# A fused attention and mixture-of-experts layer: a rank step, three small loads, table steps and one matmul put elsewhere

## The chip, the cores and the metric

The kernel runs on one core of one Trainium2 chip. The metric is the device time of one execution in microseconds (us); a lower number is better. One execution was also taken by the hardware profiler, and the rows below come from its trace. Times in a row are counted from the first instruction of that execution.

## The reference

The input x has 8 sequences of 512 tokens with 256 features. All sizes that matter follow from the reference, cut to its core:

```python
x = x + attn(layernorm(x))      # 16 heads of 64, causal mask, softmax over 512 keys, output product W_O
x = x + ffn(layernorm(x))       # 8 experts, the 2 best by gate for each token

gates = softmax(xt @ gate_w)                # xt: layernorm of x, flat over 4096 tokens
topk_g, topk_i = top_k(gates, 2)
tok_w = topk_g.sum(-1)
sel = one_hot_any(topk_i)
h = gelu(xt @ w1[e] + b1[e])                # 256 -> 128, exact gelu
y = h @ w2[e] + b2[e]                       # 128 -> 256
out = einsum('end,ne,n->nd', y, sel, tok_w)
```

## The kernel before, in words

Sequences are called batches here (b = 0 to 7), and each has 16 heads (h = 0 to 15), so there are 128 heads in all, done strictly one after another. Two heads are a pair; pair number p of the whole kernel runs from 0 to 63. Every engine has its own instruction list, written out by hand as loops over b and h, and the engines meet only at semaphores (`wait_ge` and `then_inc`). An engine does its list in order, so a step that waits holds up all that stands behind it.

Products are made in single precision with split operands: a high part, rounded to the fast format, and a low part, the rest. ScalarE (ACT) copies a result out of PSUM as the high part (`k_hi`, `q_hi`, `xnt_hi`), then VectorE (DVE) subtracts to get the low part (`k_lo` L914, `q_lo` L924, `xnt_lo` L907). `k_lo` and `q_lo` take two instructions each. After `k_lo`, SyncE (SP) copies K to the other half of the partitions with two DMAs (`duplicate`, L362), which the scores of that pair need.

TensorE (PE) does, for each head: scores (L1376), eight transposes of the previous head's probabilities and two more later (L1390), the product with V for the previous pair (L1408), a unit of other work for the batch into `aux_bank` (V products, output products, transposes for the next batch), and the K or Q product of a coming pair into `kq_bank` (L1323). `aux_bank` is one PSUM bank that all those units share; each waits in `wait_aux` until the one before it was taken out of the bank.

DVE does, for each head: in the first instructions it adds a finished output unit to x (L963) and takes the low part of the V product (`z_part`, L956) where there is one; then mask and maximum of the scores (L935, four tiles), the low part of K or Q for a coming pair, other small steps, and the reciprocals of the row sums (`invert`, L944), for which it waits for ACT's exponentials (L671). GpSimd (POOL) then divides the probabilities by those sums in place (L544), before PE transposes them.

While batch b does attention, batch b-1 has its second normalisation and gate logits, and batch b-2 (for b-2 up to 5, so in b = 2 to 7) has its routing: at h = 1 DVE selects two experts a token; at h = 2 PE makes running counts of the chosen tokens (`places`, L1428 to L1431) in `aux_bank`; DVE turns them into ranks and takes over the new running totals (`take_places`, L1057 and L1060), which frees the bank; then `slots` (L1067 to L1072) makes row indices from them. The next unit of PE in `aux_bank`, in the same head 2, is the output product of the batch before (`o1`, 24 matmuls). Batches 6 and 7 go through all experts at the end instead.

In the last batch (b = 7) the attention weights are no longer needed, and expert weights take their place: W1 is loaded at h = 9 and split at h = 10 to 12 (ACT high parts L631, POOL low parts L571), W2 is loaded after W1's low parts are made (L428), and split at h = 13 and 14 (ACT L631, POOL L578). After the last low part POOL clears a buffer (L609); then SP loads b2, and then W1 once more (L449), which ACT waits for before it goes on to the last copy of the last head. Also in b = 7, DVE makes the tables of the grouped expert blocks in eight parts, `block_tables(0)` to `(7)`, spread over heads by `TABLES_IN`, each part at the end of DVE's list for its head, after `invert`. They are chains of small instructions (31 columns in most), each waiting for the one before. At h = 11 of b = 7 DVE does `normalise_moe(6)` (L900, four instructions) behind the tables, since both use the buffer `xn`; in every other batch it does so after `invert` of h = 11 too.

After the 128 heads come 31 grouped blocks of 256 rows, and then the dense experts of batches 6 and 7, and the stores.

Idle products exist: `keep_busy` (L1437) multiplies the mask by the identity into a bank that nobody reads. Before, it is called with 5 and with 2 at the start of the kernel.

On SP's list near the start stand: `duplicate(0)`, the load of W_O, two loads of the bias b1 in 4-byte pieces (L373), the load of the gate weights (L376), `duplicate(1)`; then the loop over pairs from 2 on, with `duplicate(pair)` and the load of batch `pair`'s tokens. The biases and gate weights are waited for by ACT at h = 7 of batch 0.

Of the kernel before, what the change touches and what calls it, by code (L numbers as in the profile page):

```python
# [31 lines left out]
def build_layer(nc, x, wq_t, wk_t, wv_t, wo_t, gate_w, w1, b1_t, w2, b2, out):  # L32
    NB, SEQ, D = x.shape
    F = wq_t.shape[1]
    NE, _, CAP = w1.shape
    DH = 64
    NH = F // DH
# [8 lines left out]
    NS = NSPARSE  # L46
# [14 lines left out]
    PLACES_AT, LOGITS_IN = 2, 14  # L61
# [70 lines left out]
    with ExitStack() as ctx:  # L132
# [19 lines left out]
        mask = sb("mask", [P, SEQ])  # L152
        ident = sb("ident", [P, P])
# [94 lines left out]
        kq_bank = bank("kq_bank")  # L248
        aux_bank = bank("aux_bank")
        sc_bank = [bank(f"sc_bank{i}") for i in range(3)]  # L250
# [64 lines left out]
        PIECES_AT = {6: 1, 7: 1, 8: 2, 9: 1, 10: 1, 11: 1, 12: 2, 13: 2, 14: 1}  # L315
        FIRST_RESULT_AT = {10: (0, 1), 11: (2, 3)}

        TABLES_IN = {6: (0, 1), 7: (2,), 8: (3,), 9: (4,), 10: (5,), 11: (6, 7)}

        W1_HI_IN, W2_HI_IN = {10: 0, 11: 1}, {13: 0, 14: 1}  # L320
        W1_LO_IN, W2_LO_IN = {11: (0, 1), 12: (2, 3)}, {13: (0, 1), 14: (2, 3)}
# [27 lines left out]
        def _(sp):  # L349
# [7 lines left out]
            def duplicate(pair):  # L357

                sp.wait_ge(kq_lo, 2 * pair + 1)
                need(sp, d_dup, 32 * pair)  # L360
                for head, (src, dst) in enumerate(((0, 64), (64, 0))):
                    sp.dma_start(k_dup[dst:dst + 64, pair % 2, head, :, :].bitcast(F32),  # L362
                                 k_dup[src:src + 64, pair % 2, head, :, :].bitcast(F32)).then_inc(d_dup, 16)
# [3 lines left out]
            for c in range(2):  # L367
                sp.dma_start(w_raw[3][:, c, :].rearrange("p (g d) -> p g d", g=NG // 2),
                             wo_t[c * (F // 2):(c + 1) * (F // 2), :].rearrange("(g p) d -> p g d", p=P))\
                  .then_inc(d_w[3], 16)  # L370
            for e in (0, 4):
                first = weight_slot(e)
                sp.dma_start(b1_sb[:, first:first + 13:4].unsqueeze(2), b1_t[:, e:e + 4].unsqueeze(2),  # L373
                             allow_slow_non_contiguous=True)\
                  .then_inc(d_small, 16)
            sp.dma_start(gate_raw[:, :, :], gate_w.rearrange("(c p) e -> p c e", p=P)).then_inc(d_small, 16)  # L376
            duplicate(1)

            def load_tokens(b):
                sp.dma_start(x_tiles(b, 0, NT).rearrange("p (t d) -> p t d", t=NT),  # L380
# [24 lines left out]
                                 allow_slow_non_contiguous=True).then_inc(d_pad, 16)  # L405

            for pair in range(2, NPAIR * NB - 5):
                duplicate(pair)
                if pair < NB:
                    load_tokens(pair)  # L410
                elif pair < NB + NE - 1:
                    no_expert(pair - NB)
# [437 lines left out]
        def _(dve):  # L850
# [306 lines left out]
            for b in range(NB):  # L1157
                for h in range(NH):
                    head, p = b * NH + h, h // 2
                    pair = b * NPAIR + p  # L1160
                    for unit in units_before(b, h):
                        if unit[0] in ("o0", "o1"):
                            add_output(unit)
                        if unit in split_at and not (unit[0] == "mxt" and unit[2] == 0):
                            xnt_lo(unit)
                    if h % 2 == 0 and pair >= 2:
                        z_part(pair - 2)
                    if head == 0:
                        k_lo(1)
                        q_lo(1)  # L1170
                    mask_and_max(head)
                    for unit in units_before(b, h):
                        if unit[0] == "mxt" and unit[2] == 0:
                            xnt_lo(unit)
                    if pair + 1 < NPAIR * NB and head > 1:
                        (k_lo if h % 2 == 0 else q_lo)(pair + 1)
                    if h == LOGITS_IN and b > 0:
                        take_logits(b - 1)
                    if h == PLACES_AT and 0 <= b - 2 < NS:
                        take_places(b - 2)  # L1180
                        slots(b - 2)
                        if b - 2 == NS - 1:
                            dve.tensor_copy(tab_end, base[:, :]).then_inc(tab_step, 1)
                    if h == 1 and 0 <= b - 2 < NS:
                        select(b - 2, 0)
                    invert(head, not divides_on_pool(b, h))
                    if h == 1 and 0 <= b - 2 < NS:
                        select(b - 2, 1)
                    if h == LOGITS_IN and b > 0:
                        route_head(b - 1)  # L1190
                    if h == 3 and b < NB - 1:
                        if b < 2:
                            dve.wait_ge((d_x1, d_x)[b], (16, 16 * (NB - 2))[b])
                        stats(b + 1)
                    if h == 6 and b < NB - 1:
                        normalise(b + 1)
                    if h == 9 and b > 0:
                        stats_moe(b - 1)
                    if h == 11 and b > 0 and b < NB - 1:
                        normalise_moe(b - 1)  # L1200
                    if h == 9 and b == 0:
                        constants()
                    if 0 <= b - 2 < NS:
                        if h == 0:
                            gates(b - 2)
                            compare(b - 2)
                        if h == 2:
                            token_weights(b - 2)
                    if b == 0 and h == 8:
                        weight_lo(gate_raw[:, :, :], gates_w[:, :, 0, :], gates_w[:, :, 1, :], gates_hi, 1, gates_lo)  # L1210
                    if b == NB - 1 and h in TABLES_IN:
                        for part in TABLES_IN[h]:
                            block_tables(part)
                    if b == NB - 1 and h == 11:
                        normalise_moe(b - 1)
# [102 lines left out]
        def _(pe):  # L1318
# [112 lines left out]
                last = pe.matmul(place_part[:, 0, :], earlier[:, :], sel[:, 0, :], start=True, stop=True)  # L1431
                last.then_inc(aux_ready, 1)

            def keep_busy(count):

                for _ in range(count):
                    pe.matmul(sc_bank[0][:, :], ident[:, :], mask[:, :], start=True, stop=True)  # L1437

            pe.wait_ge(const_set, 8)
            keep_busy(5)  # L1440
# [13 lines left out]
            for b in range(NB):  # L1454
                for h in range(NH):
                    head, p = b * NH + h, h // 2
                    pair = b * NPAIR + p
                    scores(head)
                    if head == 0:

                        pe.wait_ge(kq_lo, 4)
                        for t in range(1, NT):
                            need(pe, aux_free, t + 1 if t > 1 else 0)
                            v_product(("v0", 0, t), start_bank[t % 2])
                    if head > 0:
                        transposes(head - 1, (0, 1))
                    if h % 2 == 1 and pair > 0:
                        head_outputs(pair - 1, (1, 2, 3))
                    for unit in units_of(b, h):
                        if not runs_first(unit, h):  # L1470
                            continue
                        wait_aux(unit)
                        if unit[0] == "logits":
                            logits(unit[1])
                        elif unit[0] == "places":
                            places(unit[1])
                        else:
                            v_product(unit)
                    if head > 0:
                        transposes(head - 1, (2,))  # L1480
                    if h % 2 == 0 and pair > 0:
                        head_outputs(pair - 1, (0,))
                    for unit in units_of(b, h):
                        if unit[0] == "xnt":
                            pe.wait_ge(xn_ready, unit[1] + 1)
                            wait_aux(unit)
                            xnt_unit(unit[2])
                        if unit[0] == "mxt":
                            pe.wait_ge(xm_ready, unit[1] + 1)
                            wait_aux(unit)  # L1490
                            xnt_unit(unit[2])
                        if unit[0] in ("o0", "o1"):
                            pe.wait_ge(vo_lo, 2)
                            wait_aux(unit)
                            output_unit(unit)
                        if unit[0] == "v0" and not runs_first(unit, h):
                            wait_aux(unit)
                            v_product(unit)
                    if h % 2 == 0 and 0 < head and pair + 1 < NPAIR * NB:
                        k_or_q(pair + 1, wq, 1)  # L1500
                    if h % 2 == 1 and pair + 2 < NPAIR * NB:
                        k_or_q(pair + 2, wk, 0)
# [154 lines left out]
```

## Time and profile before

| | before |
|---|---|
| runs, us | 1045.46, 1045.5, 1047.04 |
| median, us | 1045.5 |
| profiled execution, us | 1045.51 |
| span of its instructions, us | 1043.8 |
| PE busy | 1010.4 us, 97% |
| DVE busy | 713.6 us, 68% |
| ACT busy | 775.8 us, 74% |
| POOL busy | 415.9 us, 40% |
| mean granted TensorE clock | 0.998 |

The profiled execution's own time is 1.7 us longer than the span, which begins at the first instruction and ends at the last. Busy time is the time in which an engine had an instruction running. PE's matmuls overlap and their ends are modelled, so busy time of PE can cover short stalls. The chain of work that ended last, followed back from the end, runs through PE for 84% of the span.

### The profile page before, as it was taken

The numbers are of one execution on the slowest core, as the hardware profiler recorded it, in microseconds if no ns is written. First come the engines' busy times: TensorE is split into PE (matmuls) and PEld (weight loads), VectorE is DVE, ScalarE is ACT, GpSimd is POOL, SyncE is SP. The second block draws the span as 40 slices with busy tenths as digits, with TensorE's granted clock in tenths as the row PEclk, the third lists the DMA queues.
The fourth block names the chain that finished last, engine by engine and source line by source line (L and its number), as shares of the span: only waits on it lengthen the run. The fifth ranks groups of instructions, "written<-read, shape, count | busy, mean of one in ns | idle before, by whom it ended". The sixth has DMA issues, their size and how long they took to land.

```text
span 1043.8 us, 19722 instructions
## 1 busy us (share of the span) xinstructions
PE 1010.4 (97%) x6346; PEld 802.3 (77%) x6346; DVE 713.6 (68%) x2213; ACT 775.8 (74%) x1991; POOL 415.9 (40%) x688
## 2 busy tenths in 40 slices
PE   8899999999999999999999999999999999899998
PEld 4678777777777777777777777777687777699987
DVE  6766656767677767667676767676766678577647
ACT  5886878777787768786878788777878687756653
POOL 3332333323632254234533363336323444557730
PEclk9999999999999999999999999999999999999999
DMA  7133222211220121111211121111111432568556
GB/s 231 52 82 82 71 62 61 62 41 41 72 52 23 40 72 51 41 41 46 65 33 42 41 82 42 41 41 59 44 41 41 122 83 71 144 157 215 159 222 232
DMA packets 58677, 83.55 MB, mean 80 GB/s; under 512 B 19152, under 2 KB 45328, under 8 KB 57808
## 3 DMA queue, kind: packets, MB, share of 16 engines
q1 hardware_dynamic: 53296, 67.82, 24.8%
q0 software_dynamic: 5280, 14.47, 3.8%
q8 instruction: 52, 0.85, 0.3%
q14 instruction: 49, 0.40, 0.1%
HBM read 26.06 MB, written 22.62 MB: 47 GB/s over the span
## 4 chain that ended last, share of the span: by engine, by line
PE 84%; DVE 6%; ACT 4%; issue 2%; POOL 1%; DMA 1%; SPq 0%; DVEq 0%; ACTq 0%
PE aux_bank L1323 17%; PE kq_bank L1323 17%; PE sc_bank L1376 13%; PE z_bank L1408 13%; PE pt_bank L1390 11%; DVE s_sb L935 2%; PE pt_bank L1533 2%; ACT pt_sb L683 2%; PE sc_bank L1606 2%; PE kq_bank L1520 1%; PE sc_bank L1520 1%; PE sc_bank L1511 1%; DVE q_stk L924 1%; PE aux_bank L1419 1%; PE aux_bank L1352 1%
## 5 line engine op out<-in xcount | busy, mean ns | idle before, releaser
L544 POOL TENSOR_SCALAR s_sb<-s_sb,row_inv 128x512 f32<-128x512 f32 x504 | 261.3, 535 | 509.5 <-DVE row_inv L944 507.8
L671 ACT ACTIVATE s_sb<-s_sb,neg_max 128x512 f32<-128x512 f32 (+3 forms) x512 | 282.2, 555 | 12.9 <-DVE neg_max L935 6.7
L935 DVE CUSTOM_DVE_ANT_0 s_sb<-sc_bank,mask 128x512 f32<-128x512 f32 (+3 forms) x512 | 220.3, 486 | 79.0 <-PE sc_bank L1376 78.5
L683 ACT ACTIVATE pt_sb<-pt_bank 128x512 f32<-128x512 f32 (+1 forms) x384 | 198.7, 518 | 51.1 <-PE pt_bank L1390 49.7
L1323 PE MATMUL kq_bank<-xnT,w_split 128*128 128x512 f32 x756 | 204.2, 405 | 3.1 <-DVE k_dup L914 2.0
L1390 PE MATMUL pt_bank<-ident,s_sb 128*128 128x128 f32 x1280 | 188.0, 278 | 14.8 <-ACT pt_sb L683 11.0
L1376 PEld LDWEIGHTS sc_bank<-k_dup,q_stk 128*128 128x128 f32 x1024 | 171.9, 189 | 23.8 <-issue 1.0
L1376 PE MATMUL sc_bank<-k_dup,q_stk 128*128 128x512 f32 (+3 forms) x1024 | 177.9, 316 | 0.4 <-DMA k_dup<-k_dup 0.4
L1323 PEld LDWEIGHTS kq_bank<-xnT,w_split 128*128 128x128 f32 x756 | 133.0, 188 | 51.3 <-issue 13.0
L1408 PE MATMUL z_bank<-pt_sb,v_sb 128*64 128x512 f32 (+3 forms) x1024 | 166.2, 445 | 1.1 <-ACT pt_sb L683 0.6
L1390 PEld LDWEIGHTS pt_bank<-ident,s_sb 128*128 128x128 f32 x1280 | 139.7, 141 | 34.8 <-issue 23.3
L664 ACT ACTIVATE q_stk<-kq_bank 64x512 fp32r<-64x512 f32 x124 | 73.5, 593 | 78.6 <-PE kq_bank L1323 77.9
L944 DVE RECIPROCAL row_inv<-row_sum 128x2 f32<-128x2 f32 x256 | 41.2, 165 | 106.3 <-ACT s_sb L671 102.5
L1408 PEld LDWEIGHTS z_bank<-pt_sb,v_sb 128*64 128x64 f32 x1024 | 62.0, 136 | 55.6 <-issue 44.8
L1323 PEld LDWEIGHTS aux_bank<-w_split,zT 128*128 128x128 f32 x744 | 90.0, 188 | 17.4 <-issue 17.3
L1323 PE MATMUL aux_bank<-w_split,xnT 128*128 128x512 f32 x372 | 102.1, 409 | 0.0
L1323 PE MATMUL aux_bank<-w_split,zT 128*128 128x256 f32 x744 | 95.7, 284 | 4.9 <-issue 4.9
L671 ACT ACTIVATION_READ_ACCUMULATOR s_sb<-s_sb,neg_max 128x1 f32 x512 | 98.3, 192 | 0.0
L914 DVE TENSOR_TENSOR k_dup<-kq_bank,k_dup 64x512 fp32r<-64x512 f32 x128 | 87.8, 686 | 2.1 <-ACT k_dup L657 1.3
L924 DVE TENSOR_TENSOR q_stk<-kq_bank,q_stk 64x512 fp32r<-64x512 f32 x124 | 85.4, 689 | 2.8
L657 ACT ACTIVATE k_dup<-kq_bank 64x512 fp32r<-64x512 f32 x128 | 75.9, 593 | 13.1 <-PE kq_bank L1323 11.7
L1323 PEld LDWEIGHTS aux_bank<-w_split,xnT 128*128 128x128 f32 x372 | 65.3, 188 | 21.8 <-issue 5.8
(212 smaller groups left out, 1074.4 us busy)
## 6 DMA issues: line engine op xcount, KB each, us to landing
k_dup<-k_dup SPq DMA_DIRECT2D x128, 256.0 KB
xnT<-grouped_x SPq DMA_DIRECT2D x31, 256.0 KB
x_sb<-x SPq DMA_DIRECT2D x8, 512.0 KB, 5.1
grouped_x<-mask SPq DMA_DIRECT2D x15, 257.0 KB, 3.5
y<-x_sb SPq DMA_DIRECT2D x7, 512.0 KB, 3.8
v_sb<-token_y SPq DMA_DIRECT2D x3, 1024.0 KB, 7.0
v_sb<-w SPq DMA_DIRECT2D x8, 256.0 KB, 3.7
w_split<-token_y SPq DMA_DIRECT2D x2, 1024.0 KB, 11.7
```

Of the source, the lines that this page charges most:

```text
L544: last = pool.tensor_scalar(s, s, row_inv[:, head % 2, t:t + 1], 1.0, ALU.mult, ALU.mult)
L657: last = act.activation(k_dup[r, pair % 2, head, 0, :], kq_bank[r, :], ACT.Copy)
L664: last = act.activation(q_stk[r, pair % 2, head, :], q_bank[pair][r, :], ACT.Copy)
L671: act.activation(s, s, ACT.Exp, bias=neg_max[:, head % 2, t:t + 1], scale=-1.0, accum_out=row_sum[:, head % 2, t:t + 1]).then_inc(exp_done, 1)
L683: act.activation(pt_sb[:, pair % 2, head % 2, at:at + width], pt_bank[n % 2][:, 0:width], ACT.Copy)\
L914: last = dve.tensor_tensor(k_dup[r, pair % 2, head, 1, :], kq_bank[r, :], k_dup[r, pair % 2, head, 0, :].bitcast(F32), ALU.subtract)
L924: last = dve.tensor_tensor(q_stk[o, pair % 2, head, :], q_bank[pair][r, :], q_stk[r, pair % 2, head, :].bitcast(F32), ALU.subtract)
L935: dve.tensor_tensor_reduce(out=s_sb[:, head % 2, S_AT[t]:S_AT[t] + n], in0=sc_bank[unit][:, at:at + n], in1=mask[:, SEQ - n:SEQ], scale=-S ...
L1323: last = pe.matmul(out_ap, s, v, start=(n == 0), stop=(n == len(terms) - 1))
L1376: last = pe.matmul(sc_bank[unit][:, at:at + n], q_stk[:, pair % 2, head % 2, t * P:(t + 1) * P], k_dup[:, pair % 2, head % 2, part, 0:n], ...
L1390: last = pe.transpose(pt_bank[n % 2][:, at:at + P], s_sb[:, head % 2, col:col + P], ident[:, :])
L1408: last = pe.matmul(z_bank[64 * head:64 * head + 64, j * P:SEQ], v_sb[:, j, f:f + DH], pt_sb[:, pair % 2, head, PT_AT[j]:PT_AT[j] + n], sta ...
```

## The change

The four edits:

1. On DVE at h = 2 of batches 2 to 7, `take_places` now stands before `k_lo` of the next pair; `slots` stays behind `k_lo`.
2. On SP, `duplicate(1)` and `duplicate(2)` now stand before the loads of biases and gate weights.
3. In batch 7, table part 4 goes from h = 9 to h = 8, part 5 from h = 10 to h = 9, and parts 6 and 7 from h = 11 to h = 10.
4. On PE, at head 126 (h = 14 of batch 7), one idle product is made into `kq_bank`, between the scores of head 126 and the transposes of head 125. One call makes two matmul instructions.

```diff
-        TABLES_IN = {6: (0, 1), 7: (2,), 8: (3,), 9: (4,), 10: (5,), 11: (6, 7)}
+        TABLES_IN = {6: (0, 1), 7: (2,), 8: (3, 4), 9: (5,), 10: (6, 7)}
...
+            duplicate(1)
+            duplicate(2)
             for e in (0, 4):
                 first = weight_slot(e)
                 sp.dma_start(b1_sb[:, first:first + 13:4].unsqueeze(2), b1_t[:, e:e + 4].unsqueeze(2),
                              allow_slow_non_contiguous=True)\
                   .then_inc(d_small, 16)
             sp.dma_start(gate_raw[:, :, :], gate_w.rearrange("(c p) e -> p c e", p=P)).then_inc(d_small, 16)
-            duplicate(1)
...
             for pair in range(2, NPAIR * NB - 5):
-                duplicate(pair)
+                if pair > 2:
+                    duplicate(pair)
...
+                    if h == PLACES_AT and 0 <= b - 2 < NS:
+                        take_places(b - 2)
                     if pair + 1 < NPAIR * NB and head > 1:
                         (k_lo if h % 2 == 0 else q_lo)(pair + 1)
                     if h == LOGITS_IN and b > 0:
                         take_logits(b - 1)
                     if h == PLACES_AT and 0 <= b - 2 < NS:
-                        take_places(b - 2)
                         slots(b - 2)
...
-            def keep_busy(count):
+            def keep_busy(count, bank=sc_bank[0]):
 
                 for _ in range(count):
-                    pe.matmul(sc_bank[0][:, :], ident[:, :], mask[:, :], start=True, stop=True)
+                    pe.matmul(bank[:, :], ident[:, :], mask[:, :], start=True, stop=True)
...
+                    if head == NH * NB - 2:
+
+                        keep_busy(1, kq_bank)
                     if head > 0:
                         transposes(head - 1, (0, 1))
```

## Rows read from the trace of the kernel before

**Rows 1.** Waits: engine, line, releaser: us in total, times, longest us.

```profile
PE aux_bank L1323 <- issue: 4.9, 6, 0.8
PE sc_bank L1376 <- DMA k_dup<-k_dup: 0.4, 1, 0.4
```

**Rows 2.** Timeline, batch 3, head 2: start, length in us, engine, line, operation.

```profile
252.62 0.25 PE L1431 MATMUL aux_bank<-sel,earlier 128*128 128x8 f32 x1
...
253.32 1.39 DVE L914 TENSOR_TENSOR k_dup<-kq_bank,k_dup 64x512 fp32r<-64x512 f32 x2
...
254.96 0.16 DVE L1060 TENSOR_TENSOR base<-base,aux_bank 128x8 f32<-128x8 f32 x1
...
255.23 3.08 PE L1323 MATMUL aux_bank<-w_split,zT 128*128 128x256 f32 x24 [0.82 <-issue]
...
256.49 2.05 POOL L544 TENSOR_SCALAR s_sb<-s_sb,row_inv 128x512 f32<-128x512 f32 x4 [5.66 <-DVE row_inv L944]
...
258.14 1.56 PE L1323 MATMUL kq_bank<-xnT,w_split 128*128 128x512 f32 x6
```

**Rows 3.** Timeline of DVE, batch 7, heads 9 to 12 (mask of head 9 first).

```profile
857.24 0.69 DVE L935 CUSTOM_DVE_ANT_0 s_sb<-sc_bank,mask 128x512 f32<-128x512 f32 x1 [0.57 <-PE sc_bank L1376]
...
863.19 0.38 DVE L1124 TENSOR_REDUCE xn<-xn 128x31 f32<-128x248 f32 x1
...
863.83 0.18 DVE L1126 TENSOR_SCALAR xn<-xn 128x31 f32<-128x31 f32 x1
...
868.26 0.44 DVE L1128 SCALAR_TENSOR_TENSOR xn<-xn 128x31 f32<-128x31 f32 x1
...
869.75 0.32 DVE L1131 CAST tab_int<-xn 128x31 int32<-128x31 f32 x1
...
875.23 0.13 DVE L1133 TENSOR_SCALAR xn<-counts 128x1 f32<-128x1 f32 x1
...
876.59 1.24 DVE L1138 SCALAR_TENSOR_TENSOR xn<-xn 128x31 f32<-128x31 f32 x1
877.87 1.18 DVE L1139 CAST counts<-xn 128x31 int32<-128x31 f32 x1
879.08 1.38 DVE L900 TENSOR_SCALAR xn<-x_sb,mv_moe,rstd_moe 128x256 f32<-128x256 f32 x4
...
881.71 0.68 DVE L935 CUSTOM_DVE_ANT_0 s_sb<-sc_bank,mask 128x512 f32<-128x512 f32 x1
```

**Rows 4.** Timeline of PE, batch 7: K product of head 9, two products of head 12.

```profile
860.45 1.66 PE L1323 MATMUL kq_bank<-xnT,w_split 128*128 128x512 f32 x6
...
881.93 1.08 PE L1408 MATMUL z_bank<-pt_sb,v_sb 128*64 128x512 f32 x4 [0.52 <-DVE zT L956]
...
884.79 1.67 PE L1323 MATMUL kq_bank<-xnT,w_split 128*128 128x512 f32 x6 [1.19 <-DVE k_dup L914]
```

**Rows 5.** Timeline, DVE in batch 1, POOL and ACT in batch 7.

```profile
207.41 1.80 DVE L900 TENSOR_SCALAR xn<-x_sb,mv_moe,rstd_moe 128x256 f32<-128x256 f32 x4
...
876.46 2.55 POOL L571 TENSOR_TENSOR w_split<-v_sb,w_split 128x512 fp32r<-128x512 f32 x2
...
892.38 1.06 ACT L631 ACTIVATE w_split<-v_sb 128x1024 fp32r<-128x1024 f32 x1 [0.66 <-DMA v_sb<-w]
```

**Rows 6.** The chain that ended last, near its step at 905 us: start, length, what.

```profile
905.61 2.27 DMA v_sb<-w
```

**Rows 7.** Timeline of PE: idle products at the start; transposes of head 125.

```profile
10.47 1.88 PE L1437 MATMUL sc_bank<-mask,ident 128*128 128x512 f32 x4
...
893.21 1.09 PE L1390 MATMUL pt_bank<-ident,s_sb 128*128 128x128 f32 x8 [0.86 <-POOL s_sb L544]
```

**Rows 8.** Stretches: us, busy time by engine, PEclk (granted clock), DMA share, GB/s.

```profile
898.00:900.00 2.00, 2.00 (x8) 1.79 (x7) 1.02 (x4) 1.87 (x6) 1.73 (x5) 0.50 0.56 121
```

**Rows 9.** Timeline of SP's queue near the start.

```profile
20.57 1.20 SPq L373 DMA_DIRECT2D b_sb<-b_t  x2
...
23.26 17.74 SPq L362 DMA_DIRECT2D k_dup<-k_dup  x4
```

## The prediction

> **What bounds the kernel now.** I read the page's busy shares first, then the waits of each engine, then the timeline of one ordinary head 2 and of the last batch, and last the chain that ended last. The page has PE busy for 97% of the span, and the chain runs through PE for 84%: through the 128 heads nearly all time is PE work, so a DVE, POOL or DMA step costs only where PE stands still for it. The reader should therefore look for PE's own idle rows. Two places touch this change. The waits of PE list 4.9 us in 6 places of 0.8 us before an `aux_bank` product, put down to "issue" because no single releaser was found [rows 1]; there are also six batches (2 to 7) with a rank step. And in batch 7 PE waits twice in head 12, both times for DVE [rows 4].
>
> **Edit 1, ranks ahead of K's low part.** The timeline of head 2 of batch 3 shows what "issue" is. The counts are in the bank at 252.87 (252.62 + 0.25). DVE is then still at the mask, and at 253.32 it goes on to `k_lo`, 1.39 us, and only then to `take_places`, whose second instruction ends at 255.12; PE's output product, which needs the bank, begins at 255.23 after 0.82 us idle [rows 2]. With the ranks first, they start at 253.32. The two instructions run from about 254.72 to 255.12 in this trace, so 0.4 us: the bank is free at about 253.75. PE would want it at 255.23 - 0.82 = 254.41, so 0.65 us are to spare and the whole 0.82 us goes. Six times, by the row that groups them: 4.9 us.
>
> What is put back: `k_lo` ends 0.4 us later, at about 255.15. PE's Q product needs it, and that would start at 258.14 - 0.82 = 257.3 [rows 2], 2.2 us later, so it costs nothing; the duplication DMA behind `k_lo` is for head 4, two heads on, and is covered too. DVE's total work in the head is the same, so `slots`, `invert` and POOL's division keep their absolute times (division ends 258.54). PE transposes this head only after its Q product (258.14 + 1.56, less 0.82, is 258.9) and the next scores, so that too is in time. Without that cover each 0.1 us would cost 0.6 us over the six batches. Both ends for this edit: it can give no more than 4.9, and, if the next waits took half of it, 2.5. I take 4.9.
>
> **Edit 3, tables a head sooner.** Before, at h = 11 of batch 7, DVE works on parts 6 and 7 from 875.23 to 879.08 (3.85 us), then `normalise_moe`, then an addition and `z_part`, and reaches the mask of head 12 (head 124 of 128) at 881.71 [rows 3]. PE pays 0.52 + 1.19 = 1.71 us [rows 4]. And behind PE's wait hangs the longer chain: `invert` of that head, POOL's division and its low parts of W1, the load of W2 that waits for them, and ACT, which stands 0.66 us for that load before its copy at 892.38 [rows 5].
>
> Gain: with the tables gone from h = 11, `normalise_moe` starts at about 875.3, right behind `invert`, while POOL is dividing. In batch 1 the same four instructions there took 1.80 us against 1.38 alone [rows 3, 5]; the last may also meet POOL's W1 step, which begins at 876.46 and takes 1.28 for each of its two instructions [rows 5], so I put their end at 878.0 instead of 880.46. The addition and `z_part` then end in time for scores that PE finished by about 879.1, and the mask moves from 881.71 to about 879.4, 2.3 us sooner. Both waits of PE go (1.71). The division of that head, the low parts and the W2 load come about 2.2 us sooner (a little less than the mask, since ACT's exponentials then queue behind its own copy), so W2 has landed at about 890.2, while ACT is free at 892.38 - 0.66 - 1.71 = 890.0. The tail thus moves by 2.2 us; from there all steps follow one from another as before.
>
> Cost: the steps come earlier and must fit there.
> - Part 4 at h = 8: three instructions, 863.19 to about 864.04, so 0.85 us [rows 3]. DVE stood idle 0.57 before the mask of head 9, so the mask is 0.3 late. If POOL's division of that head holds up two of the three, as much as 0.65. The low part of Q in head 9 then comes late by as much, and PE's K product at 860.45 [rows 4] follows it with no room. I take 0.4.
> - Part 5 at h = 9 takes the place of part 4. Before it ran from 868.26 to 870.07, 1.8 us for four instructions, beside a division [rows 3]; at h = 9 it stands behind the statistics, when POOL has finished dividing, and four such instructions alone should need about 0.85 us, by the 0.18 of the last one of part 4 plus the gap. So nothing changes there. If it took 1.8 us, `z_part` would be 1.0 us late and PE would lose up to 1.0.
> - Parts 6 and 7 at h = 10 in place of part 5: six instructions. Their 3.85 us before was for the most part two that took 1.24 and 1.18 [rows 3]. Beside one division and then a quiet POOL I expect 2.3 us, 0.5 more than part 5 had, inside the room before the next mask. At the full 3.85 the mask of head 11 would be 1.6 late and PE would lose about 0.9 at the last transposes of head 10.
>
> Sum of edit 3: 2.2 - 0.4 = 1.8 us gained. Ends: 2.2 with no cost; 2.2 - 0.65 - 1.0 - 0.9 = -0.35, a small loss.
>
> The two long table instructions are a row worth reading twice: each begins inside a POOL instruction of the W1 step and ends as that one ends (876.46 + 1.28 = 877.74 beside 877.83) [rows 3, 5]. The Trainium skill, "SBUF — State Buffer", section "Who interferes with whom", has a rule for it: DVE and GpSimd share a port pair, held for a whole instruction, and the other "fully blocks". This trace agrees. The rule speaks for moving the tables and against what moves into their place: `normalise_moe` would be the one to block, which is the first rival.
>
> **Edit 2, biases behind the third duplication.** The three loads fill SP's queue from 20.57 to 23.26 [rows 9], so `duplicate(1)` can go 1.3 us sooner (K's low part is ready at 21.9). Nobody gains: the only wait of PE for a duplication is one of 0.4 us, for pair 0 [rows 1], which was issued before the biases, and DVE is busy behind it. The loads now go out at about 41 us; ACT wants them at head 7. Token loads behind them go 2.7 us later and are wanted a batch later. Bounds 0.4 gained and 0.4 lost; I take 0.
>
> **Edit 4, the idle product.** Two matmul instructions; four took 1.88 us at full clock at the start [rows 7], so about 0.9 us. They stand where PE waits for the division of head 125, 0.86 us by the modelled end and some 0.25 more by the starts [rows 7]. So the cost is 0; if that wait were gone, 0.9. What it may give: granted clock is 0.50 at 898 to 900 us [rows 8], the lower level of 1.2 GHz, after PE had idled 1.71, 0.86 and 0.4 us in the stretch before. With less idle time the clock may stay at 2.4 GHz, and the last scores and transposes would be some 0.7 us quicker. But ACT's last copy, and with it PE's last V product, waits for the second W1 load, in the chain at 905.61 to 907.88 [rows 6]. That load hangs on POOL's W2 step, which does not use those matmuls. So 0.
>
> **Sum.** 1045.51 - 4.9 - 1.8 = 1038.8 us. The profiled execution agrees with the median of the runs (1045.5), so this is also the forecast of the median. Own range: 1038.2 to 1039.6.
>
> **Rivals.**
> A. `normalise_moe` is blocked by both instructions of POOL's W1 step. It would end at about 879.4 (876.46 + 2.55 and its own last 0.35), the mask of head 12 at 880.6, and of the 2.2 us only 1.1 would be left, less 0.4: 1045.51 - 4.9 - 0.7 = 1039.9. For: the two long rows. Against: three of four instructions should be through before 876.9. If the tables also stretch as bounded above, edit 3 gives nothing: 1040.6.
> B. The low clock does not go but shifts: with PE through sooner it falls later, in the blocks, where PE is never free. The 2 us at half speed of [rows 8] lose 1.0, and for the time on both sides of them that the low clock also takes I put 0.7: 1038.8 + 1.7 = 1040.5. For: it did fall once. Against: less idle time before.
> C. The clock stays up and the copy was not held by the load alone: 1038.8 - 0.7 = 1038.1.
> D. Half of edit 1 is taken by the next wait: 1038.8 + 2.4 = 1041.2. Against: 2.2 us of room for `k_lo`.
> E. Slower than before. Place: DVE's wait for PE's counts, which now stands ahead of `k_lo`. If the counts came late, DVE would idle there and `k_lo`, then the Q product, be late. Price: each us beyond the 2.2 of room, six times. It passes 6.7 us of gain when the counts come 3.3 us after the mask; in the trace they are 0.45 us before its end. Or DVE's order does not do what it says and the gap stays: 1043.7.
>
> **Chances.** Forecast 0.62, A 0.15, B 0.06, C 0.08, D 0.04, E with the gap that stays 0.05, of which 0.02 slower. About 0.2% (2.1 us) is what a measurement of this kernel can tell from no change. Only E falls outside that gain: faster 0.94, within 0.04, slower 0.02. Range 1037.3 to 1041.0: C below with the noise of a run, A, B and most of D above.
>
> **What would show it.** The six `aux_bank` waits gone from PE's list, L1060 before L914 in head 2; PE's waits in head 12 of batch 7 gone; the mask there about 2.3 us sooner against its scores; L1138 and L1139 near 0.2 to 0.4 us; L900 beside POOL's L571, whose length tells A; granted clock near 898 us; and the second W1 load still the releaser of ACT's last copy. The prediction is wrong if head 2 shows a new wait of PE, or heads 8 to 11 of batch 7 lose more than 1 us.

## The result and the profile after

Times are medians in us; a ratio is the changed kernel over the kernel before on the same chip, with its 95% interval.

| | before | after | ratio |
|---|---|---|---|
| runs | 1045.66 | 1039.78 | 0.9936 [0.9919, 0.9954] |
| profiled execution | 1045.5 | 1040.0 | |
| its span | 1043.8 | 1038.3 | |

Forecast was 1038.8 with a range of 1037.3 to 1041.0. The ratio means 6.7 us less (4.8 to 8.5), the medians differ by 5.9, the two spans by 5.5. One of the four runs of after took 1037.61 at a mean granted clock of 1.0; the other three took 1039.55 to 1040.06 at 0.997. That difference of about 2 us is as large as what edit 3 was forecast to give (1.8).

The waits of PE in the kernel after (engine, line, releaser: us, times, longest) no longer hold an `aux_bank` entry put down to "issue" [rows 1]. The three waits for `k_dup` stand in before too (two in batch 0, one in head 8 of batch 7), none of them in a head 2. The line numbers of after are two or three higher than before.

```profile
PE pt_bank L1393 <- ACT pt_sb L685: 10.6, 29, 0.9
...
PE kq_bank L1326 <- DVE k_dup L916: 0.9, 3, 0.4
...
PE kq_bank L1326 <- DVE xnT L909: 0.6, 1, 0.6
...
PE kq_bank L1326 <- DVE q_stk L926: 0.3, 1, 0.3
```

The timeline of DVE in batch 3, head 2, after (start, length, engine, line, operation). The ranks now stand ahead of `k_lo`, and the bank is free at 255.59:

```profile
255.21 0.18 DVE L1059 TENSOR_TENSOR logit<-aux_bank,base 128x32 f32<-128x32 f32 x1
255.43 0.16 DVE L1062 TENSOR_TENSOR base<-base,aux_bank 128x8 f32<-128x8 f32 x1
255.51 1.38 DVE L916 TENSOR_TENSOR k_dup<-kq_bank,k_dup 64x512 fp32r<-64x512 f32 x2
```

And PE's in the same head. The output product begins at 256.22 with no bracket behind it, where before it had 0.82 of idle [rows 2], and the next product has none either:

```profile
255.21 1.08 PE L1411 MATMUL z_bank<-pt_sb,v_sb 128*64 128x512 f32 x4
256.22 3.10 PE L1326 MATMUL aux_bank<-w_split,zT 128*128 128x256 f32 x24
259.16 1.08 PE L1326 MATMUL kq_bank<-xnT,w_split 128*128 128x512 f32 x4
```

The timeline of DVE in batch 7 after, heads 9 to 12, against [rows 3]:

```profile
853.77 0.18 DVE L1128 TENSOR_SCALAR xn<-xn 128x31 f32<-128x31 f32 x1
853.98 0.69 DVE L937 CUSTOM_DVE_ANT_0 s_sb<-sc_bank,mask 128x512 f32<-128x512 f32 x1
...
859.93 0.16 DVE L1130 SCALAR_TENSOR_TENSOR xn<-xn 128x31 f32<-128x31 f32 x1
...
860.58 0.18 DVE L1133 CAST tab_int<-xn 128x31 int32<-128x31 f32 x1
...
865.01 0.13 DVE L1135 TENSOR_SCALAR xn<-counts 128x1 f32<-128x1 f32 x1
...
866.53 0.33 DVE L1140 SCALAR_TENSOR_TENSOR xn<-xn 128x31 f32<-128x31 f32 x1
866.90 0.18 DVE L1141 CAST counts<-xn 128x31 int32<-128x31 f32 x1
...
872.03 2.77 DVE L902 TENSOR_SCALAR xn<-x_sb,mv_moe,rstd_moe 128x256 f32<-128x256 f32 x4
876.04 0.68 DVE L937 CUSTOM_DVE_ANT_0 s_sb<-sc_bank,mask 128x512 f32<-128x512 f32 x1
```

And PE's there, against [rows 4, 7]. One small wait has come, before the K product of head 9; both waits of head 12 have gone; the idle product fills the gap before the transposes of head 125.

```profile
857.19 1.68 PE L1326 MATMUL kq_bank<-xnT,w_split 128*128 128x512 f32 x6 [0.34 <-DVE q_stk L926]
...
878.12 1.08 PE L1411 MATMUL z_bank<-pt_sb,v_sb 128*64 128x512 f32 x4
...
879.54 1.63 PE L1326 MATMUL kq_bank<-xnT,w_split 128*128 128x512 f32 x6
...
886.91 1.07 PE L1440 MATMUL kq_bank<-mask,ident 128*128 128x512 f32 x2
887.94 1.09 PE L1393 MATMUL pt_bank<-ident,s_sb 128*128 128x128 f32 x8
```

**Where the time went.** Each head has one first mask instruction (128x512, L935 before, L937 after), so its start is a clock along the whole kernel. Start before less start after, in us:

| batch, head | lead of after | step since the row above |
|---|---|---|
| 0, 0 | -0.42 | first load of x landed at 5.20, not 4.79 |
| 0, 3 | -1.88 | -1.46, low clock at 39 to 43 |
| 2, 3 | -1.0 | +0.88, first rank step |
| 6, 3 | 2.52 | +3.5, four more of them |
| 7, 3 | 3.68 | +1.16, the sixth, and 0.26 in batch 6 behind head 3 |
| 7, 9 | 3.26 | -0.42, part 4 of the tables |
| 7, 12 (head 124) | 5.67 | +2.41, tables gone from h = 11 |
| head 127 | 5.77 | +0.10 |
| output product in the tail | 5.62 | -0.15 |

The steps of the forecast are all there. What isn't in it stands in the first two rows: 1.88 us lost before the first rank step. (The 0.26 in batch 6 is no edit's either: profiles without edit 1 show 0.02 to 0.39 at the same place.) The windows of after (us, busy by engine, granted clock, DMA share, GB/s) show it, where before has 1.00 in each of the three:

```profile
38.00:40.00 2.00, 1.66 (x10) 0.81 (x9) 1.99 (x10) 1.84 (x6) 0.00 (x0) 0.80 0.01 4
40.00:42.00 2.00, 2.00 (x6) 0.76 (x3) 0.68 (x3) 1.68 (x7) 1.35 (x3) 0.50 0.30 66
42.00:44.00 2.00, 2.00 (x9) 1.58 (x9) 0.00 (x0) 0.51 (x1) 0.72 (x2) 0.85 0.93 198
```

Near the end the low clock is still there, for about as long as before [rows 8] (the 898 to 900 stretch at 0.50), though the idle product was meant to work against it. The first two rows are windows of after; the other two, in the next fence, are its ACT copy and its chain, against [rows 5, 6]:

```profile
892.00:894.00 2.00, 2.00 (x7) 1.48 (x6) 0.80 (x4) 2.00 (x7) 1.86 (x4) 0.63 0.61 143
894.00:896.00 2.00, 2.00 (x12) 2.00 (x11) 1.47 (x8) 1.42 (x4) 1.83 (x3) 0.52 0.76 211
```

```profile
886.82 1.06 ACT L633 ACTIVATE w_split<-v_sb 128x1024 fp32r<-128x1024 f32 x1 [0.39 <-DMA v_sb<-w]
...
900.05 2.21 DMA v_sb<-w
```

Both came 5.56 us sooner (892.38 and 905.61 before), which is the lead at head 126 (5.55): the tail moved as one piece.

### The profile page after: what moved, and what is told of

It reads as the page before. It is cut to its first block, busy times and chain, and to the rows that moved or that the text cites. A ratio compares the mean times of both kernels' runs of the same rounds, so it can differ in the third digit from the quotient of the medians.

```text
span 1038.3 us, 19726 instructions
## 1 busy us (share of the span) xinstructions
PE 1013.2 (98%) x6348; PEld 803.5 (77%) x6348; DVE 711.9 (69%) x2213; ACT 776.0 (75%) x1991; POOL 416.6 (40%) x688
## 4 chain that ended last, share of the span: by engine, by line
PE 84%; DVE 6%; ACT 5%; issue 1%; POOL 1%; DMA 1%; SPq 0%; DVEq 0%; ACTq 0%; POOLq 0%
PE aux_bank L1326 16%; PE kq_bank L1326 16%; PE sc_bank L1379 13%; PE z_bank L1411 13%; PE pt_bank L1393 11%; ACT pt_sb L685 2%; PE pt_bank L1539 2%; DVE s_sb L937 2%; ACT s_sb L673 2%; PE sc_bank L1612 2%; PE kq_bank L1526 1%; PE sc_bank L1526 1%; PE sc_bank L1517 1%; DVE q_stk L926 1%; PE aux_bank L1422 1%
## 5 line engine op out<-in xcount | busy, mean ns | idle before, releaser
L937 DVE CUSTOM_DVE_ANT_0 s_sb<-sc_bank,mask 128x512 f32<-128x512 f32 (+3 forms) x512 | 220.2, 486 | 78.2 <-PE sc_bank L1379 77.6
```

What stands on the lines that cost most here:

```text
L937: dve.tensor_tensor_reduce(out=s_sb[:, head % 2, S_AT[t]:S_AT[t] + n], in0=sc_bank[unit][:, at:at + n], in1=mask[:, SEQ - n:SEQ], scale=-S ...
```

## The experiments

Two theories went in. The forecast's: two local gains, edits 1 and 3, that add up, and two edits that cost nothing. The rival: part of the result is the clock and not the edits, either because an edit brings the low clock about (edit 2 changes what runs near 41 us; edit 4 stands before the late one) or because it falls by chance. "Lead" below is the table's number, against the profile of before.

### One edit at a time, on one chip

The edits are hunks of the diff shown above: the moved `take_places(b - 2)`; the line `TABLES_IN`; the `duplicate` lines; `keep_busy(1, kq_bank)`.

> Edit 1 alone (ranks ahead of K's low part). Theory 1, each edit is worth what its own stretch shows: 5.3 us faster than the kernel before (0.88 us in each of six batches, as the masks of heads 3, 35, 51, 67, 83, 99 and 115 shift between the two traces), so near 1040.2. Theory 2, part of the gain is taken back at the start by what came with it (the masks of batch 0 come 1.9 us later in the changed kernel's trace): 3.4 us. An extra low clock near 40 us in this kernel too would speak for chance.

Measured 1042.45, ratio 0.9966 [0.9952, 0.9979]. The profile has a lead of 0.9 more per batch and 5.35 at batch 7, head 3, the whole of edit 1. The medians differ by only 3.5, the number of theory 2, but its place is not: at head 3 of batch 0 the lead is -0.01, so nothing was lost at the start of this trace. The runs fall in two groups: 1040.5 to 1041.3 at a mean clock of 0.997 to 0.998, and 1043.7 to 1044.3 at 0.993. In the profiled one the low clock near the end lasts over 6 us, and the lead falls from 5.20 at head 126 to 3.41 at head 127 and 4.50 at the output product: some 0.7 us are lost for good. This execution is one of the quicker group; what cost the other group 3 us no trace shows.

```profile
890.00:892.00 2.00, 2.00 (x13) 2.00 (x13) 1.68 (x9) 1.32 (x5) 0.81 (x1) 0.61 0.47 79
892.00:894.00 2.00, 2.00 (x8) 0.67 (x7) 0.74 (x5) 2.00 (x8) 1.33 (x3) 0.50 0.59 151
894.00:896.00 2.00, 2.00 (x6) 1.21 (x5) 0.00 (x0) 0.66 (x1) 1.98 (x4) 0.50 0.79 224
896.00:898.00 2.00, 2.00 (x14) 1.96 (x12) 1.82 (x8) 1.02 (x3) 1.51 (x3) 0.68 0.45 130
```

> Edit 3 alone (table parts a head sooner). Theory 1: 1.9 us faster, all of it between head 9 of batch 7 and the second W1 load: head 9's mask 0.4 us late, head 12's 2.4 us sooner. Theory 2, the table steps only give when PE's other waits are gone too: no change within 0.5 us.

Measured 1045.31, ratio 0.9992 [0.9982, 1.0001]. In its profile the lead changes by -0.43 at head 9 and by +2.48 at head 124, 2.0 in all above what it was at head 7 of batch 6, still so at the output product. So edit 3 does its work in this trace, and the median does not show it. The trace too has the early low clock, and lost 1.4 us to it; whether the other runs lost theirs in the same way isn't shown. It has no edit 2, so edit 2 isn't needed for that.

```profile
38.00:40.00 2.00, 1.66 (x9) 0.50 (x6) 1.99 (x8) 2.00 (x6) 0.00 (x0) 0.71 0.01 4
40.00:42.00 2.00, 2.00 (x7) 1.00 (x4) 0.35 (x3) 1.34 (x6) 1.68 (x3) 0.50 0.47 98
```

> Edit 2 alone (biases and gate weights behind the third duplication). Theory 1: no effect, within 0.3 us of before; if a low clock appears near 40 us in some runs, the same happens to the kernel before. Theory 2: this edit brings the low clock near 40 us, and with it 1.4 us: 1.4 slower in most runs.

Measured 1046.97, ratio 1.0005 [0.9996, 1.0014], and a lead of 0.0 to 0.1 as far as head 125: nothing there, as forecast, though the medians differ by 1.05. The profiled execution then lost 1.4 us at head 126, where the W2 load landed late (ACT waited 2.12 us for it, against 0.66 in [rows 5]), and 0.7 more to a low clock at 897 to 904 (the lead is -2.11 at the output product).

> Edit 4 alone (one idle product at head 126). Theory 1: no effect on the time, within 0.3 us, since PE waits there for the division; the low clock at 898 to 901 us may go or move, and the time does not follow, since the second W1 load holds ACT's last copy. Theory 2, the low clock goes and the time with it: 0.7 faster. Theory 3, the product is in the way: up to 0.9 slower.

Measured 1047.81, ratio 1.0019 [1.001, 1.0028]: slower, where nothing was expected. PE's timeline shows no loss at the product, since the transposes behind it start at 893.16 (893.21 before) [rows 7]; the loss is behind them, where PE waits 1.96 for DVE, whose input is behind ACT's copy, and that copy for the W2 load:

```profile
892.13 1.07 PE L1437 MATMUL kq_bank<-mask,ident 128*128 128x512 f32 x2
893.16 1.09 PE L1390 MATMUL pt_bank<-ident,s_sb 128*128 128x128 f32 x8
896.21 1.95 PE L1419 MATMUL aux_bank<-gates_w,xnT 128*128 128x16 f32 x16 [1.96 <-DVE xnT L907]
```

```profile
893.88 1.06 ACT L631 ACTIVATE w_split<-v_sb 128x1024 fp32r<-128x1024 f32 x1 [2.23 <-DMA v_sb<-w]
```

The load's last part was issued at 889.55 here and at 889.60 before, and landed 4.31 us after that here and 2.75 before, so it is the transfer that was slow. The same late load stood in the profile without the product (edit 2 alone: issued at 889.51, 4.24 us), so it comes without the product too. By the medians of the four, -3.5, -0.6, +1.1 and +1.9, the sum would be -1.1; the change measured as a whole gives five to seven times that. Those medians don't add up, and the traces show one reason: each execution has its own share of low clock and late loads. The steps of the leads do add up: 5.35 + 2.0 and nothing twice, or 7.35, against the 7.1 of all four below.

### The whole, and the whole without one edit

These four ran on a second chip.

> The changed kernel itself, as the measure for the other three on the same chip. Theory 1 (edits 1 and 3 add up, the rest is chance): 7.2 us faster than before where both have no extra low clock and an equally quick W2 load, and in the median 5 to 7 faster. With the medians of the four edits alone (3.5 + 0.6 - 1.1 - 1.9 faster, so 1.1) it would be near 1 us faster: that is theory 2, that the edits cost each other what they give.

Measured 1038.68 (1038.27 to 1039.65), ratio 0.993 [0.9917, 0.9943], or 7.3 us less (6.0 to 8.7). The profile has no early low clock: a lead of 5.37 at batch 7, head 3, 4.94 at head 9, 7.36 at head 124, 7.08 at the output product, and a span of 1036.8, 7.0 less than before. That is the change without the chance at its start.

> Edits 1, 2 and 3, without the idle product at head 126. Theory 1 (the product is hidden in PE's wait for the division): equal to all four within 0.5 us. Theory 2 (the product costs what it cost alone, 1 to 2 us): 1 to 2 us faster than all four. Theory 3 (it keeps the clock up): slower than all four by 0.5 to 1, with a lower mean clock.

Measured 1039.86, ratio 0.9938 [0.9925, 0.995]; span 1036.9. The low clock is at 890 to 893, in the same place and as long as with the product. By this profile the product neither costs nor gives: the spans differ by 0.1. The medians don't say so. This one is 1.2 above that of all four, more than theory 1 allows, but the two intervals overlap, and the mean clocks of the runs (0.997 to 1.0 in both) are not lower without the product, as theory 3 wants.

> Edits 1, 3 and 4, with the biases where they were. Theory 1 (the duplications' place on SP's list matters to nobody): equal to all four within 0.5 us. Theory 2 (it brings the low clock near 40 us): 1 us faster than all four in the median, with fewer runs at the lower mean clock.

Measured 1039.58, ratio 0.9942 [0.9926, 0.9957]; span 1036.5. The median is 0.9 above all four, not 1 us below, so theory 2 fails; the intervals overlap, and one of the six runs took 1043.39 at a mean clock of 0.993. The profile has no low clock at all, which by chance is the test of rival C. Head 127 is reached with a lead of 7.51, 0.8 more than in the profile of all four. Then ACT waits the longer for the second W1 load, first in all four, then here:

```profile
900.98 0.42 ACT L774 ACTIVATE s_sb<-v_sb 128x256 f32 x1 [1.05 <-DMA v_sb<-w]
```

```profile
901.08 0.42 ACT L772 ACTIVATE s_sb<-v_sb 128x256 f32 x1 [1.17 <-DMA v_sb<-w]
```

and at the output product the lead is 6.98 against 7.08. So a low clock of some 3 us at 890 to 893 costs nothing there, because this load sets the end, as the forecast said of edit 4.

> The changed kernel and two idle products more, at head 2 of batch 0, where PE waits 1.7 us for the normalised probabilities of head 1; they are written to the bank of the V product, which is free then. Theory 1 (the low clock near 40 us follows PE's idle time there, and comes by chance): it does not come any more, and the median is 0.7 to 1.4 us better than that of all four, while the best runs are equal. Theory 2 (the products are in the way): up to 0.3 us slower in the best runs.

```
+                    if head == 2:
+                        pe.wait_ge(aux_free, aux_at["v0", 0, NT - 1] + 1)
+                        keep_busy(2, z_bank)
                     if head > 0:
                         transposes(head - 1, (0, 1))
```

Measured 1038.53 (1037.89 to 1038.94), ratio 0.9927 [0.9914, 0.994]; span 1036.1, clock 1.0 throughout. Its median is the lowest of all, but 0.15 us from all four is less than the runs scatter, and theory 1 wanted 0.7 to 1.4. All four had no early low clock in its own profile, so there may have been little to gain.

### The product, the clock and POOL's lock taken further

> Edit 4 alone once more, on whichever chip comes. It was 2 us slower in the first job, yet taking it out of all four gave nothing. Theory 1 (its trace then had a slow W2 load, 1.4 us longer, which the product cannot cause): this time within 0.5 us of before, at a quick load. Theory 2 (the product costs by itself when heads 11 and 12 are as before): again 1 to 2 us slower.

Measured 1047.3, ratio 1.0012 [1.0002, 1.0021]. The median is again above that of before, by 0.7. The profile says otherwise: this time the W2 load was in time (ACT waited 0.76), the clock stayed at 1.0, and the lead is within 0.2 of 0 to head 125, 0.12 at head 126, 0.04 at the output product. Runs of it reach 1049 at mean clocks of 0.994 to 0.995; which stretches were slow in them, no trace shows.

> The changed kernel with three idle products at head 126 in place of one: six matmul instructions, 0.43 us each, 2.6 us. PE's wait there has room for about 1.1. Theory 1 (the one product is hidden, and the price beyond the room is paid by the transposes of head 125 only): these begin 1.5 us later; ACT's last step before the masks of head 126 has 0.7 us of room, so 0.7 to 1 us slower than all four. Theory 2 (PE is not on the path there at all): no change.

The edit is `keep_busy(3, kq_bank)` in place of 1. Measured 1039.67, ratio 0.9939 [0.9927, 0.9952]; 1.0 us above all four, on another chip. The six matmul instructions no longer fit the gap:

```profile
885.10 2.79 PE L1440 MATMUL kq_bank<-mask,ident 128*128 128x512 f32 x6
887.73 1.04 PE L1393 MATMUL pt_bank<-ident,s_sb 128*128 128x128 f32 x8
```

The transposes came at 887.73 here and at 886.24 with one product, 1.5 us later as expected. But that isn't what made this execution slower. ACT's first exponentials of head 126 began at 888.86 against 888.71, and its copy behind the second W1 load at 901.05 against 900.98: most of the 1.5 us was gone by then. The lead at the output product is 6.10 against 7.08, and this last us is lost behind that copy. The low clock, which was not removed, stood at 900 to 904 here and at 890 to 893 with one product, and PE's last V product, which nothing holds any more, took 4.07 us in one piece, starting at 900.15. At full clock its two parts took 1.08 and 1.52, with a wait of 0.78 between them, from 899.86 on. Here, then with one product:

```profile
900.15 4.07 PE L1411 MATMUL z_bank<-pt_sb,v_sb 128*64 128x512 f32 x16
```

```profile
901.72 1.52 PE L1411 MATMUL z_bank<-pt_sb,v_sb 128*64 128x384 f32 x12 [0.78 <-ACT pt_sb L685]
```

So the 1.0 us that theory 1 forecast came out, in the trace for another reason: the place of the low clock. What the two further products cost by themselves at that copy is 0.07 us, or 0.2 counting that this execution was 0.12 ahead at head 124.

> The changed kernel, but POOL makes all four low parts of W1 at h = 12, none at h = 11. Theory 1 (normalise_moe at h = 11 took 2.77 us in place of 1.80 because its fourth instruction stood behind POOL's W1 step): it takes 1.8 us, and the mask of head 124 comes up to 1.0 us sooner; but the W2 load waits for POOL's four W1 steps, 2.5 us longer, so the whole is 1.5 to 2.5 us slower than all four. Theory 2 (something else slows it): it takes 2.7 us still.

```
-        W1_LO_IN, W2_LO_IN = {11: (0, 1), 12: (2, 3)}, {13: (0, 1), 14: (2, 3)}
+        W1_LO_IN, W2_LO_IN = {12: (0, 1, 2, 3)}, {13: (0, 1), 14: (2, 3)}
```

Measured 1043.32, ratio 0.997 [0.996, 0.9981]. `normalise_moe` now runs beside the division alone:

```profile
871.80 1.80 DVE L902 TENSOR_SCALAR xn<-x_sb,mv_moe,rstd_moe 128x256 f32<-128x256 f32 x4
875.72 0.69 DVE L937 CUSTOM_DVE_ANT_0 s_sb<-sc_bank,mask 128x512 f32<-128x512 f32 x1 [0.58 <-PE sc_bank L1379]
```

That is 1.80, just as in batch 1 [rows 5], against 2.77 in after. The 0.97 are what POOL's first W1 instruction cost DVE. Hardly any of it reached PE: DVE now waits 0.58 for PE's scores, and the lead grows by 2.57 from head 9 to head 124, against 2.41. And POOL pays it back: with four low parts at h = 12 the W2 load goes out late, and ACT waits 3.14 us for it, so the lead falls to 3.01 at head 126. By the ratios this kernel is 4.2 us slower than all four, not the 1.5 to 2.5 of theory 1. The profiles show 4.8 at the output product: 2.8 lost between heads 124 and 126 with that load, 1.4 already there at head 124, the early low clock, and 0.6 by a longer low clock near the end.

> The kernel before with two idle products at head 2 of batch 0, in PE's 1.7 us wait. Theory 1 (the low clock near 40 us comes by chance after that wait, in the kernel before too, and costs 1.4 us): no low clock there, the runs near 1047 get rarer, the best are as before, and the median is 0.3 to 0.8 us better. Theory 2 (the low clock there belongs to the changed kernel): no change in either.

The kernel before with the same two products at head 2. Measured 1045.84 (1045.04 to 1046.85), ratio 0.9995 [0.9986, 1.0004]. No early low clock in its profile. Its longest run is 1046.85; of the 26 runs of before beside it, 12 took 1046.96 or more. The median is 0.7 lower, inside theory 1's range, but the interval of the ratio holds 1. That fits with the early low clock being what made them long; only one trace stands behind it, and the cause isn't shown.

## Why the prediction was right, and where it wasn't

**Edit 1.** Right, and mis-sized by a little: forecast 6 times 0.82, or 4.9; measured 0.88 per batch, 5.3 in all (5.35 with this edit alone, 5.37 with all four). The step was read from the bracket of PE's row, which counts from a modelled end. By starts alone the trace gives the measured size: before, the output product began 1.90 behind the V product ahead of it (the first row below, to 255.23 in [rows 2]); after, 1.01 behind (255.21 to 256.22). That is 0.89.

```profile
253.33 1.08 PE L1408 MATMUL z_bank<-pt_sb,v_sb 128*64 128x512 f32 x4
```

Rival D did not occur: nothing took half of it. Nor E: the two rank instructions began at 255.21 as the mask ended, with no wait for the counts (in the bank at 254.76).

**Edit 3, the gain.** Forecast: `normalise_moe` 2.7 us long, the mask of head 124 moved by 2.3, the chain behind it by 2.2. Measured: 2.77; 2.41 from head 9 on; and the W2 copy 2.30 from there (5.56 less 3.26). Rival A needed both of POOL's W1 instructions to block DVE. Only one did: the fourth instruction of `normalise_moe` began at 873.43 and ended at 874.80, and the POOL row of after (in the fence) has its two W1 instructions from 873.33, the first ending at 874.65. The addition and `z_part` that follow on DVE took their usual 0.69 each beside the second.

```profile
873.33 2.63 POOL L573 TENSOR_TENSOR w_split<-v_sb,w_split 128x512 fp32r<-128x512 f32 x2
```

The Trainium skill, "SBUF — State Buffer", section "Who interferes with whom", says of a DVE instruction in a mode that takes both port pairs that whoever of DVE and GpSimd issues first has the shared pair for the whole instruction and the other "fully blocks". These runs agree: 2.77 with a W1 instruction in the way, 1.80 without.

**Edit 3, the cost.** Forecast 0.4 at head 9, measured 0.42 or 0.43 in all eight profiles of kernels with this edit. Part 5 took 0.83 (0.85 forecast), parts 6 and 7 took 2.07 (2.3), with L1138 and L1139, the 1.24 and 1.18 of [rows 3], now 0.33 and 0.18 as L1140 and L1141. Net 1.9 to 2.0 against 1.8.

**Edit 2.** Nothing, as forecast: alone, a lead of 0.0 to 0.1 up to head 125.

**Edit 4.** The product took 1.07 and not 0.9, still inside the gap. That it neither costs nor gives is what the traces show; the medians of the product alone, 1.9 and 0.7 above before, say something else, which stays open. Rival C's premise failed twice over: the clock did not stay up for the product, and where it stayed up without being asked, PE's output product came no sooner (a lead of 6.98 against 7.08). Rival B, a low clock in the blocks, didn't come either, though the early one at head 2 of batch 0 is its like in another place. The price of 1.7 us that rival B was given was near: a low clock cost 1.4 at 39 us, and about 1.0 over the last V product with three idle products.

**The sum.** 1038.8 forecast, 1039.78 measured: the term that was missing is neither an edit nor a rival but the state of the clock at 39 to 43 us, 1.46 us in this profile, with 0.42 of a later first load. Against the terms (5.3 + 1.9 = 7.2) the profile without these shows 7.0. The prediction took [rows 8] to be the one place where the clock falls, since the trace of before shows just that one, and had no term for places where it could fall. The range held the time by luck in this part: the room above the forecast had been left for rivals that didn't come.

**Left open.** Why the product alone measured 1.0012 and 1.0019 times before in two sets of runs, both intervals above 1, while its traces show a clean fit and leaving it out of all four gains nothing. In one of the two traces the W2 load was late; whether that is more frequent with the product, two traces can't tell. Also what decides whether the clock falls near 39 us, and whether two early products really prevent it.

## What to carry to other kernels

A wait put down to "issue" that recurs once per batch is worth reading in one timeline. Here the engine that held the buffer did something first that nobody needed yet, and swapping the two paid the wait times the number of batches, since what was put back had 2.2 us of room. When small steps are moved beside another engine, look for the one long instruction they will meet, and count how many of yours are still to run by then. Where edits are worth 1 to 2 us of 1045, follow the start of one repeated instruction through both traces rather than the medians: it separates each edit's step from a clock that fell or a load that came late. And an expected number that comes out is not yet its reason: with three idle products the forecast 1 us came from elsewhere.

## What the hardware showed that was not expected

- PE waited 1.66 us before the transposes at 36.99 us in before and 1.68 before those at 37.46 in after, and 0.34 before the next ones in both. In after the granted clock then went to 0.50 (1.2 GHz) at 39.2 us and cost 1.4 us, in before it stayed at 1.00 (2.4 GHz). The same fall stands in the profiles of edit 3 alone and of the moved W1 parts, and not in the eight other profiles of kernels without early products, among them edits 1, 2 and 4 alone and all four again. With one product `z_bank` taking 1.98 us in place of 1.08, it is seen at once:

```profile
39.24 1.98 PE L1411 MATMUL z_bank<-pt_sb,v_sb 128*64 128x512 f32 x4
```

- What a low clock near the end costs depends on where it stands against the second W1 load. One of some 3 us ahead of ACT's copy behind that load cost nothing. One of over 6 us ahead of it cost 0.7, counted from head 126 to the output product, in each of the four profiles that have one (edit 1 alone, edit 2 alone, the moved W1 parts, before with two products); in all four that copy waited for PE (0.27) and no longer for the load. One of some 3 us behind the copy (three products) cost about 1.0.
- The W2 load's landing varies from one execution to the next: ACT waited 0.66, 0.76, 2.12 and 2.23 us for it (before, the product alone the second time, edit 2 alone, the product alone the first time) with the same work ahead of it. Its last part was issued at 889.4 to 889.6 in each and took 2.75, 2.85, 4.24 and 4.31 us to land. Where it is late by 1.4 us, so is everything behind it.
- What follows the output product, the grouped blocks included, took 133.1 to 133.7 us in all fourteen profiles, with no low clock among the blocks in any.
